# Twelve of sixteen output-projection tiles issued among the last attention slots, another order of the first attention transfers, and q and k computed in packed blocks

### Which function is being tuned?

```python
h = tok(x)                                  # embed, 768 -> 192, gelu, 192 -> 192
h = h + attn_mix(layernorm(h))              # 12 heads of 16; keys go through a log-sum-exp over 192 mixtures
h = h + ffn(layernorm(h))                   # x + causal attention (12 heads), then x + mixture of 8 experts, top 2
h = h + attn_diff(layernorm(h))             # 24 half heads of 8, two softmaxes subtracted, RMS norm per head
h = h + moe(layernorm(h))                   # 16 experts, top 4, swiglu
# each attention:
q, k, v = x @ Wq + bq, x @ Wk + bk, x @ Wv + bv
out = softmax(q @ k.T * scale) @ v          # per head
y = out @ Wo + bo                           # added to the residual
```

### What was edited?

The output projection of batches 0 to 2 is issued inside the first two attentions, in six even slots after the last unit's maxima, two tiles each; GpSimd adds residual and bias for them, and `project_out` does the last four tiles. h is fetched back in the attention and no longer at the mixture stage's end. The first chunks are loaded by SyncE (0 and 2) and ScalarE (1), the fourth and the weights later; later chunks are issued in half the slots. q and k are computed in three blocks of 128 rows per batch in place of four of 96; in the first projection, where only q is made, in six blocks in place of eight.

```diff
-    for name in ("wq", "wk", "wv"):
-        par[name] = sb("par_" + name, [HC, 2, C], F32)
-    for name, shape in (("bq", [HC, 2]), ("bk", [HC, 2]), ("bkp", [P, 2]), ("bv", [P, C]), ("wo", [P, NC4, C]), ("bo", [P, C]),
+    for name, shape in (("wqk", [HC, 2, 2 * C]), ("wv", [HC, 2, C]), ("bqk", [P, 3]), ("bkp", [P, 2]), ("bv", [P, C]), ("wo", [P, NC4, C]), ("bo", [P, C]),
...
-        x = sb("x", [HC, R, S])
-        rest = sb("rest", [HC, R, S])
-        piece = [sb(f"piece{i}", [HC, R, S], BF16) for i in range(3)]
+        x = sb("x", [P, R, S])
+        rest = sb("rest", [P, R, S])
+        piece = [sb(f"piece{i}", [P, R, S], BF16) for i in range(3)]
...
-        items = [("q", c, b) for c in range(2) for b in range(B)]
         if keys is None:
-            items += [("k", c, b) for c in range(2) for b in range(B)]
+            items = [("qk", c, b) for b in range(B) for c in range(3)]
+        else:
+            items = [("q", c, b) for b in range(0, B, 2) for c in range(3)]
...
+        def rows_of(what, c, b):
+
+            if what == "qk":
+                ends = [[(0, P, q_pieces, 0, b)], [(0, 64, q_pieces, P, b), (64, P, k_pieces, 0, b)], [(0, P, k_pieces, 64, b)]]
+                return ends[c]
+            return [(0, P, q_pieces, 0, b + c)] if c < 2 else [(0, 64, q_pieces, P, b), (64, P, q_pieces, P, b + 1)]
...
-                    out = q_pieces if what == "q" else k_pieces
-                    for i in range(copies[what]):
-
-                        sp.wait_ge((hi_ready, mid_ready, lo_ready)[i % 3], n + 1)
-                        first = i * hd + c * hd // 2
-                        sp.dma_start(out[b, first:first + hd // 2, :, :].rearrange("d c (h s) -> (d c h) s", s=S),
-                                     piece[i % 3][:, n % R, :]).then_inc(pieces_out[n % R], 16)
+                    for i in range(3):
+
+                        sp.wait_ge((hi_ready, mid_ready, lo_ready)[i], n + 1)
+                        for lo, hi, to, first, batch in rows_of(what, c, b):
+                            for copy in range(i, to.shape[1] // hd, 3):
+                                rows = to[batch, copy * hd:(copy + 1) * hd, :, :].rearrange("d c (h s) -> (d c h) s", s=S)
+                                sp.dma_start(rows[first:first + hi - lo, :], piece[i][lo:hi, n % R, :]).then_inc(pieces_out[n % R], 16)
...
+                        elif what == "qk":
+                            mm = nc.tensor.matmul(out[:], wqk[:, h, c * P:(c + 1) * P], xT[0:HC, h, b * S:(b + 1) * S],
+                                                  start=h == 0, stop=h == 1)
...
+                    if what == "q" and c == 2:
+                        for h in range(2):
+                            mm = nc.tensor.matmul(out[64:P, :], wqk[:, h, P:C], xT[0:HC, h, (b + 1) * S:(b + 2) * S],
...
-                sp.dma_start(h_words, h_home).then_inc(returned, 16)
                 sp.wait_ge(stored, 48 * 4)
-                sp.wait_ge(returned, 32)
+                sp.wait_ge(returned, 16)
...
-        return [(j, n) for n in range(count) if n * span // count == i] if R <= j < CHUNKS else []
+        return [(j, n) for n in range(count) if n * (span // 2) // count == i] if R <= j < CHUNKS else []
+
+    def out_at(g):
+
+        i = g - SLOTS * T - 2
+        return i // 2 if tail is not None and 0 <= i < 12 and i % 2 == 0 else None
...
-                for j in range(R):
-                    sp.wait_ge(filled, j + 1)
+                def first(j):
+
+                    if K0 > FILL:
+                        sp.wait_ge(filled, j + 1)
                     for dst, src in blocks(j):
                         sp.dma_start(dst, src).then_inc(loaded[j], 16)
-                for to, source in ahead:
-                    sp.dma_start(to, source).then_inc(ahead_in, 16)
+                first(0)
+                if K0 > FILL:
+                    first(1)
+                first(2)
                 for g in range(G):
+                    if g == SLOTS + 4:
+                        first(3)
+                    if 2 * SLOTS * subs <= g < 2 * SLOTS * subs + len(ahead):
+                        to, source = ahead[g - 2 * SLOTS * subs]
+                        sp.dma_start(to, source).then_inc(ahead_in, 16)
...
+                    if tail is not None and t == T:
+
+                        pool.wait_ge(ahead_in, 16 * len(ahead))
+                        for p in range(3):
+                            part = slice(p * TPB, (p + 1) * TPB)
+                            nc.gpsimd.tensor_tensor(with_bias[:, part, :], resid[:, part, :],
+                                                    bo[:].unsqueeze(1).to_broadcast([P, TPB, C]), ALU.add).then_inc(based, 1)
...
+                    if out_at(g) is not None:
+                        i = out_at(g)
+                        n = ring["out", i]
+                        if i == 0:
+                            pe.wait_ge(ahead_in, 16 * len(ahead))
+                        wait_slot_emptied(pe, ring["spread", i // 2, NORMS - 1])
+                        wait_slot_free(pe, n)
+                        for a in range(2):
+                            tile = 2 * i + a
+                            for c in range(NC4):
+                                mm = nc.tensor.matmul(slot[n % 2][:, a, 0:C], yT[:, c, tile * P:(tile + 1) * P], wo[:, c, :],
+                                                      start=c == 0, stop=c == NC4 - 1)
+                        mm.then_inc(slot_ready[n % 2], 1)
...
+                if K0 == FILL:
+                    row = 0
+                    for qp, kp, length in runs:
+                        act.dma_start(qs[row:row + length * hd, 1, :], q_pieces[0, qp * hd:(qp + length) * hd, 1, :])\
+                            .then_inc(loaded[1], 16)
+                        act.dma_start(ks[row:row + length * hd, 1, :], k_pieces[0, kp * hd:(kp + length) * hd, 1, :])\
+                            .then_inc(loaded[1], 16)
+                        row += length * hd
...
+                    if out_at(g) is not None:
+                        i = out_at(g)
+                        n = ring["out", i]
+                        dve.wait_ge(based, i // 2 + 1)
+                        wait_slot_ready(dve, n)
+                        nc.vector.tensor_tensor(rows_out[:, 2 * i:2 * i + 2, :], slot[n % 2][:, :, 0:C],
+                                                with_bias[:, 2 * i:2 * i + 2, :], ALU.add).then_inc(slot_free[n % 2], 1)
...
-def project_out(nc, k, sem, tag, yT, resid, out):
+def project_out(nc, k, sem, tag, yT, resid, out, first=0):
 
     QT = NT // 4
+    F = first
     wo, bo = k["par"]["wo"], k["par"]["bo"]
     with ExitStack() as cx:
         base = cx.enter_context(nc.sbuf_tensor(tag + "base", [P, NT, C], F32))
@@ -1311,28 +1386,30 @@
         with nc.Block() as block:
             @block.gpsimd
             def _(pool):
-                for q in range(4):
+                for q in range(F // QT, 4):
                     part = slice(q * QT, (q + 1) * QT)
                     nc.gpsimd.tensor_tensor(base[:, part, :], resid[:, part, :], bo[:].unsqueeze(1).to_broadcast([P, QT, C]), ALU.add)\
                         .then_inc(based, 1)
 
             @block.vector
             def _(dve):
-                for t in range(NT):
-                    dve.wait_ge(based, t // QT + 1)
-                    dve.wait_ge(projected, t + 1)
+                for t in range(F):
+                    nc.vector.bn_stats(k["stats"][:, t, :], out[:, t, :])
+                for t in range(F, NT):
+                    dve.wait_ge(based, t // QT - F // QT + 1)
+                    dve.wait_ge(projected, t - F + 1)
                     nc.vector.tensor_tensor(out[:, t, :], slot[t % 4][:, 0:C], base[:, t, :], ALU.add).then_inc(added, 1)
-                    if t:
-                        dve.wait_ge(added, t)
+                    if t > F:
+                        dve.wait_ge(added, t - F)
                         nc.vector.bn_stats(k["stats"][:, t - 1, :], out[:, t - 1, :])
-                dve.wait_ge(added, NT)
+                dve.wait_ge(added, NT - F)
                 nc.vector.bn_stats(k["stats"][:, NT - 1, :], out[:, NT - 1, :])
 
             @block.tensor
             def _(pe):
-                for t in range(NT):
-                    if t >= 4:
-                        pe.wait_ge(added, t - 3)
+                for t in range(F, NT):
+                    if t >= F + 4:
+                        pe.wait_ge(added, t - F - 3)
...
-                project_out(nc, k, sem, "o0_", yT, h, h)
+                       ahead=[(h[:].rearrange("p t c -> p (t c)"), h_home)] + output(d["mix"]) + projection(d["ffn"]) + affine(d["ffn"]["ln1_w"], d["ffn"]["ln1_b"]), tail=(h, h))
+                project_out(nc, k, sem, "o0_", yT, h, h, first=3 * TPB)
 
...
-                           ahead=output(d["ffn"]) + projection(d["diff"]) + affine(d["ffn"]["ln2_w"], d["ffn"]["ln2_b"]))
-                    project_out(nc, k, sem, "o1_", yT, x1, x2)
```

(84 more changed lines are left out.)

2 lines of the change are left out of this document (1 added, 1 removed).

### What does the profiler show before the change?

One profiled execution on the slowest core, in us unless ns is written; L12 is line 12 of the kernel. 1 busy time (PEld: TensorE's weight loads), 2 busy tenths in 40 slices (PEclk: granted clock), 3 DMA queues, 4 the chain that ended last, 5 costly groups with the idle time before them and its releaser, 6 DMA issues. The chain is left out here.

```text
span 3067.5 us, 37055 instructions
## 1 busy us (share of the span) xinstructions
PE 2536.7 (83%) x11736; PEld 1354.1 (44%) x11737; DVE 2154.8 (70%) x3002; ACT 1903.9 (62%) x2685; POOL 1603.9 (52%) x989
## 2 busy tenths in 40 slices
PE   6759999899998899959957874996699996549996
PEld 3423433333333343412234444995322221549995
DVE  2699999989998899737646535113777773577775
ACT  1399999999999999816723541442257772024442
POOL 2279999999999999900020110453101111117774
PEclk9889999999999999969977985997779997669997
DMA  3410000000000000141105203673411100228884
GB/s 107 141 34 0 1 0 0 11 0 1 0 0 11 1 0 1 41 85 49 39 11 106 65 24 108 170 177 91 124 46 49 47 19 2 90 84 231 228 229 139
DMA packets 118774, 196.58 MB, mean 64 GB/s; under 512 B 33522, under 2 KB 87984, under 8 KB 116528
## 3 DMA queue, kind: packets, MB, share of 16 engines
q1 hardware_dynamic: 93076, 161.34, 18.2%
q0 software_dynamic: 24320, 31.71, 4.8%
q10 hardware_dynamic: 1244, 1.87, 0.2%
HBM read 151.72 MB, written 44.50 MB: 64 GB/s over the span
## 5 line engine op out<-in xcount | busy, mean ns | idle before, releaser
L804 PE MATMUL mk_total<-mk_buf,ident 128*128 128x512 f32 x1824 | 809.0, 598 | 108.5 <-ACT mk_buf L671 79.8
L781 POOL TENSOR_TENSOR mk_buf<-mk_buf,mk_neg_max 128x2048 f32<-128x2048 f32 x134 | 608.2, 4565 | 0.0
L804 PEld LDWEIGHTS mk_total<-mk_buf,ident 128*128 128x128 f32 x1824 | 341.1, 190 | 571.5 <-issue 377.1
L720 DVE SCALAR_TENSOR_TENSOR mk_lowest<-mk_buf,tab,mk_lowest 128x1024 f32<-128x1024 f32 x418 | 537.8, 1287 | 48.8 <-ACT mk_buf L665 15.3
L1196 DVE TENSOR_REDUCE a_top<-a_slot 128x2 f32<-128x1024 f32 (+3 forms) x384 | 417.8, 1120 | 165.1 <-PE a_slot L1080 104.4
L1162 ACT ACTIVATE a_pt<-a_score 128x512 f32<-128x512 f32 (+3 forms) x768 | 371.2, 560 | 179.5 <-PE a_score L1101 109.8
L665 ACT ACTIVATE mk_buf<-keys,tab 128x1024 f32<-128x1024 f32 x382 | 449.9, 1228 | 18.6 <-PEq L439 18.6
L1080 PE MATMUL a_slot<-a_ks,a_qs 72*128 72x512 bf16 (+4 forms) x768 | 244.0, 395 | 78.5 <-DMA a_ks<-k_pieces 61.1
L675 ACT ACTIVATE mk_buf<-mk_buf,tab 128x1024 f32<-128x1024 f32 x268 | 291.6, 1135 | 19.3 <-POOL mk_buf L781 19.3
L1049 POOL CAST a_top_all<-a_top 128x16 bf16<-128x16 f32 x48 | 9.5, 198 | 538.4 <-PE a_score L1101 326.7
L1705 POOL DMA_INDIRECT m_sums<-m_e_y,m_put x120 | 190.5, 1587 | 115.9 <-ACT m_e_y L1848 78.3
(11 more groups left out here) (332 smaller groups left out, 3976.7 us busy)
## 6 DMA issues: line engine op xcount, KB each, us to landing
m_e_w<-in_moe_w SPq DMA_DIRECT2D x120, 579.0 KB, 4.3
a_ks<-k_pieces SPq DMA_DIRECT2D x144, 64.0 KB, 2.6
a_qs<-q_pieces SPq DMA_DIRECT2D x132, 64.0 KB, 2.5
q_pieces<-p_piece SPq DMA_DIRECT2D x72, 96.0 KB, 1.9
a_ks<-k_pieces SPq DMA_DIRECT2D x36, 192.0 KB
a_qs<-q_pieces SPq DMA_DIRECT2D x33, 192.0 KB
m_sums<-mk_scaled SPq DMA_DIRECT2D x16, 384.0 KB, 4.7
k_pieces<-p_piece SPq DMA_DIRECT2D x64, 96.0 KB, 1.9
```

Source lines behind the costliest of these rows:

```text
L720: nc.vector.scalar_tensor_tensor(out=out, in0=pair(q)[:, j % 2, :], scalar=column(2, q, j % 2), in1=lowest[:] if j else snap[:], op0=ALU.s ...
L781: nc.gpsimd.tensor_tensor(pair(q), pair(q), neg_max[:, (n - 1) % 2, :].unsqueeze(1).to_broadcast([P, 2, W]), ALU.subtract).then_inc(off_po ...
L804: mm = nc.tensor.matmul(total[n % 2][:, w:w + 512], k["ident"][:], pair(q)[:, u, w:w + 512], start=p == 0 and u == 0, stop=False)
```

### How fast was the old version?

| what | us |
|---|---|
| measured median | 3069.03 |
| the profiled execution's own time | 3069.25 |
| its span | 3067.5 |
| PE, DVE, ACT, POOL busy | 2536.7, 2154.8, 1903.9, 1603.9 |
| first attention: its first transfer is issued | 1346.85 |
| its memsets by DVE (L1187), four of 1.76 | 1347.33 to 1355.51 |
| its first reduction by DVE (L1196) | 1355.54 |
| its last exponentials (L1162) begin; its output projection begins | 1537.99; 1554.65 |
| causal attention: output projection begins | 1830.33 |
| a q or k block of 96 rows: second projection (PE), third (DVE) | 1.72, 2.12 |

### Did it help?

Run time went down by 0.72%.

The changed kernel took 3046.51 us (median of four runs, 3044.15 to 3049.62), beside 3068.53 us before: ratio 0.9928, 95% interval 0.9917 to 0.994, 22 us less. The forecast was 3037 us with a range from 3021 to 3046; the time lies half a microsecond outside it.

A forecast was written before the change was run, and what follows sets the result against it. No single engine was taken to bound the whole span; each stage has its own limit. Terms 4 + 14 + 14 + 1 = 33 us, less 1 us for h's transfer, off 3068.53 us gave 3037 us, range 3021 to 3046.

The forecast's parts named there:

- h fetched in the attention: Before the first attention: moving the transfer that brings back h, the last one its stage waits for, frees about 4 us.
- The 1 us set aside: Second unit's rows in the attention: 1 us subtracted from the sum for h's 1.5 MB running beside them.
- The output tiles: First two attentions: about 11.7 us leaves each output projection, six pairs add nearly 11.7 us again; net gain 1 us in all.
- the bound for "slower": Twelve output-tile pairs costing three times their own 1.95 us, about 47 us, with h delaying rows: 3078 us; slower's chance 0.01.
- Packing, 4 x 1.72 + 4 x 2.12 us: Second and third projections: 16 blocks become 12, saving 1.72 and 2.12 us per block, 15 us, cut to 14 for denser stores.
- The first projection, no gain forecast: First projection: packing into blocks of 128 rows keeps its PE work, so no gain was counted.
- The rows of maxima, 6.3 us and 8 us: Attention starts: sending row maxima at once saves 6.3 us in the first, about 8 of PE's 9.16 us idle in the causal.

### Why was the prediction wrong?

The main cause of the measured gain, 22 us, is that three things outside the moved output tiles got shorter: h no longer comes back at the mixture stage's end (4.8 us), the first rows of maxima no longer queue behind loads (8.7 us at the start of two attentions, of which 7.8 were lost again with the old transfers), and q and k need fewer blocks (about 6 us). A new spacing of the later loads took 2.8 us of this back, and the expert stage and the third attention came out 5.2 us shorter in the one profile of the changed kernel. The gain from h is read from the traces alone. With the old first transfers put back the kernel took 3052.7 us, with the old blocks 3054.5 us, where the changed one stands at 3049 us by its ratio; these differences lie inside overlapping intervals, and the stage times carry them. The output tiles themselves brought nothing: with them put back it took 3050.1 us. The forecast of 32 us was too large because the packing was sized at 14 us and the earlier rows of maxima at 14.

**h fetched in the attention, forecast 4 us: right.** From the last key piece to the attention's first memset it went from 12.68 to 7.89 us. Before, the last key store had landed by 1341.7 us and h at 1346.35, half a microsecond before the attention began. The 1 us set aside for what h's transfer would disturb wasn't measured by itself; while h was under way the second unit's rows left 0.02 us after they were copied.

**The output tiles, 11.7 us off two projections and nearly as much onto the attention's last slots: right.** The stretch with the tiles grew by 11.4 and 10.7 us, the projections shrank by 10.9 and 11.4. A key tile's step went from 2.56 to 4.6 us. The reasoning that held: PE works in order, ScalarE had already waited 0.59 us for each set of scores, so a pair of tiles delays the next scores by its whole length although PE has gaps. The 11.7 us don't follow from the line that they were given with, as three quarters of 17.99 us are 13.5; they are twelve times the 0.975 us from tile to tile in that trace. Nor does the bound for "slower" add up: 3037 and 47 more are 3084 us, not 3078.

**Packing, 4 x 1.72 + 4 x 2.12 us: wrong, and the largest miss.** The step assumed that a block goes on costing what PE or VectorE needs for it. The number of blocks fell from 16 to 12, but the stores stayed at 48 and 64, and they got slower to issue: 0.30 to 0.45 us for nearly every store of 96 rows before, 0.44 to 0.60 once they flow now. The middle block of each batch holds half of q and half of k, and its half-height stores are twice as many: in the second projection six in 3.7 us, where PE needs 1.72. One queue issues them all at about 0.57 us each: 12 per batch are 6.8 us, beside PE's 5.2; 16 are 9.05, beside VectorE's 6.4. VectorE then waits for buffers (10.9 us). With a third of the stores issued by GpSimd, same bytes, both stages ended 9.7 us earlier and the kernel took 3032.4 us; so what the packing lacked was issue.

In the second stage the late blocks also cost the clock. PE idled 4.64 us before the products for v, its granted clock was 0.54 over the next 5.2 us, and the first products followed at 1.28 us where before all followed at 0.65; the whole row took 10.8 us in place of 8.5. With the old blocks, and with GpSimd's help, PE idled 1.0 us there, the clock stayed at 1.00 and the row took 8.5 us. This took back most of what fewer blocks had won: the second stage gained 1.2 us in this profile and nothing in four other variants with the same packing and stores (64.4 to 65.1 us, beside 64.7 before), the third 2.4 to 3.7 us.

The Trainium skill, DMA: Bandwidth & Descriptors, under "Issuing engines are not separate DMA queues", says that transfers begun on several engines run on the same 16 DMA engines, and that issuing from several saves only the sequencer's time, usually small beside the transfer. The first half agrees with these traces: in the first attention ScalarE's loads of the second chunk had all landed 18.3 us after the first of them was issued, and after 10.8 us once SyncE held its third chunk back. But here the sequencer's time was the limit, with the DMA engines 0.64 busy in full flow and 0.78 once GpSimd issued a third, and the measurement decides.

**The first projection, no gain forecast: wrong by 3 us.** Its first copy stood 16.6 us before the first key, and stands 13.6 before it now; with the old blocks it is 16.6 again. Two of the six blocks need twice the matmuls, but each pair of 64-column matmuls, one into the lower and one into the upper half of the partitions, runs at the same time. The trace of before had it in the key blocks, read too late: starts at 124.20 and 124.22 us, 0.64 us each. The Trainium skill, TensorE: Matmul & The Clock Gate, Part 3 on packing small matmuls, says that matmuls at different tile positions run concurrently in the array; the trace agrees.

**The rows of maxima, 6.3 us and 8 us: half right.** They did leave at once (copied until 1365.20, sent at 1365.22), but the gain was 2.5 and 6.2 us. The step took the units before them as unchanged. Three chunks at once fill the DMA engines (0.97 busy, 129 GB/s; before, they were as full, 0.96, but with one chunk after the other), so the second chunk came 3.0 us late in the first attention and 3.7 in the causal one, and the first one 1.2 us late. With the third chunk sent only after the second, the starts were 3.6 and 2.9 us shorter and the kernel took 3042.0 us.

**Later loads issued in half the slots, not in the sum: missed.** They bundle ahead of the rows of maxima in the same queue. The causal attention, with its short slots, lost 5.2 us by it and the first won 2.4; with the loads spread out again both went back to within 0.2 us of before.

### What carries over to other kernels?

When work is packed into fewer and larger pieces, count what is not packed with it: here the stores, at 0.57 us of one queue's issue each, took over from PE and VectorE as the limit, and an idle engine as second issuer released it. A block that straddles two destinations doubles its stores. A wait of a few microseconds on PE can cost more than itself: after 4.64 us of it the next products ran at half speed until the clock came back. Work put into the gaps of an engine that runs in order is free only if the next instruction there isn't awaited; look at whether the consumer already idles in each step. A transfer sent earlier takes its bandwidth from one that is needed sooner: send in order of need, and hold back what isn't needed yet.

### What did the runs show of the hardware?

- In full flow the packed stores took SyncE 0.44 to 0.60 us of issue each, those of a split block (64 rows) nearly all 0.59 to 0.60 and the others (128 rows) mostly 0.44 to 0.46. GpSimd took 0.53 to 0.64 us and ScalarE 0.33 to 0.85 in the second projection. Where GpSimd issued a third of them, the stores of the second projection took 1.7 to 2.6 us from issue to landing (medians by size and issuer), beside 1.8 to 2.1 with SyncE alone.
- Pairs of float32 matmuls of 64 columns into the two halves of the partitions started 0.01 to 0.05 us apart and cost no more than one.
- Loads of 64 KB chunks kept 16 DMA engines 0.97 busy at only 129 GB/s, while the projections' stores moved 197 GB/s at 0.64 and, with GpSimd's help, 235 at 0.78.
- In the second projection the products for v ran at a granted clock of 1.00 after 1.0 us without work for PE, and at 0.54 for the first 5.2 us after 4.64 us without.
